# A decoder layer on one core: another order of the loop's steps and of the first transfers

### What does this kernel compute?

```python
x = x + attn(_layernorm(x))            # 32 heads; queries and keys live in 4 latent numbers a head
x = x + cross(_layernorm(x), ctx)      # against ctx_1024, 128 columns a sequence
x = x + ffn(_layernorm(x))             # 512 x 512 weight plus 8 weighted LoRA products
# attn:
C_q = x @ Wq_d + bq_d ; C_kv = x @ Wkv_d + bkv_d
q = (C_q @ W_qk + b_qk).reshape(b, s, 32, 4)
attn = softmax(einsum('bqhd,bkd->bhqk', q, C_kv) / 2)
out = einsum('bhqk,bkhd->bqhd', attn, (C_kv @ Wv_u + bv_u).reshape(b, s, 32, 16)) ; return out @ Wo + bo
```

### What was edited?

In the loop TensorE does `p1_qc` ahead of the second half of `p3_scores`, `p1_cT` ahead of its first half, and `p2_scores` of the next pair ahead of `p3_out`. ScalarE copies the queries' parts ahead of the exponential of the first half, and centres x1 at the start of the next step. VectorE takes the next pair's maximum ahead of `p3_x1`. At the front the second pair's transfers are issued once the first's turned x has landed, the output weights' once the first's x has landed, and the feed-forward and cross weights' once the first queries have been stored; `p0_load(1, 1)` moves behind the second queries' store. The fill of `qst` goes from GpSimd to VectorE, and the mean over the latent weights is a sum on VectorE and one product in place of four.

```diff
...
         wup = front[:, DC * 32:DC * 32 + P + LAT]
         blat = front[:, DC * 32 + P + LAT:FRONT]
+        wsum = sb("wsum", [P, 32])
         wlatc = sb("wlatc", [P, DC, 32])
         qb = sb("qb", [P, P + LAT])
...
             sp.dma_start(front[:], io["front"]).then_inc(s["ld_front"], 16)
+            sp.dma_start(xin[0][:], x_d[0:P, :]).then_inc(ld_x[0], 16)
+            sp.wait_ge(ld_t[0], 16)
+            sp.nop(nofuse=True)
             sp.dma_start(xT[1][:].rearrange("p c t -> p (c t)"), xT_d[P:2 * P, :]).then_inc(ld_t[1], 16)
             sp.dma_start(xin[1][:], x_d[P:2 * P, :]).then_inc(ld_x[1], 16)
...
                 p0_load(1, 0)
                 p1_out(0, 0)
-                p0_load(1, 1)
                 p1_in(0, 0)
                 sp.dma_start(bo[:], io["L0_attn_bo"].rearrange("(a n) -> a n", a=1).broadcast_to([P, D])).then_inc(s["ld_bo"], 16)
                 p2_load(0, 0)
                 p1_out(0, 1)
+                p0_load(1, 1)
                 p1_in(0, 1)
                 p1_out(1, 0)
...
                 p0_rstd(0, 0)
-                for u in range(2):
-                    nc.gpsimd.memset(qst[u][:].bitcast(mybir.dt.uint32), 0).then_inc(s["qst_zero"], 1)
                 p1_q(0, 0)
                 p1_values(0, 0)
...
         def _(act):
             act.dma_start(xT[0][:].rearrange("p c t -> p (c t)"), xT_d[0:P, :]).then_inc(ld_t[0], 16)
-            act.dma_start(xin[0][:], x_d[0:P, :]).then_inc(ld_x[0], 16)
-            act.dma_start(vbd[:].rearrange("p c h j -> p (c h j)"), io["value_blocks"]).then_inc(s["ld_wo"], 16)
-            act.dma_start(wo[:], io["L0_attn_Wo"].rearrange("(c p) n -> p c n", p=P)).then_inc(s["ld_wo"], 16)
+
+            def out_load():
+
+                act.wait_ge(ld_x[0], 16)
+                act.nop(nofuse=True)
+                act.dma_start(vbd[:].rearrange("p c h j -> p (c h j)"), io["value_blocks"]).then_inc(s["ld_wo"], 16)
+                act.dma_start(wo[:], io["L0_attn_Wo"].rearrange("(c p) n -> p c n", p=P)).then_inc(s["ld_wo"], 16)
             def ffn_load(k):
...
             def early():
+                out_load()
                 p1_lat(0, 0)
-                ffn_load(0)
                 p1_lat(0, 1)
-                cross_load()
                 p1_qT(0, 0)
                 p1_c(0, 0)
+                act.wait_ge(q_out[0], 16)
+                act.nop(nofuse=True)
+                ffn_load(0)
+                cross_load()
+                p1_qT(0, 1)
+                p1_c(0, 1)
                 ffn_load(1)
                 lora_load()
-                p1_qT(0, 1)
-                p1_c(0, 1)
                 p1_lat(1, 0)
                 p1_qT(1, 0)
...
                 p4_exp(0, 0, 1)
                 p4_weights(0, 0)
-                p3_center(0, 1)
             def step(r, n):
                 if n[1] is not None:
                     p1_lat(n[1], 1 - r)
+                if n[4] is not None:
+                    p3_center(n[4], r)
                 if n[4] is not None:
                     p4_gv(n[4], r)
...
                 if n[5] is not None:
                     p5_x2(n[5], 1 - r)
-                if n[3] is not None:
-                    p3_exp(n[3], 1 - r, 0)
                 if n[1] is not None:
                     p1_qT(n[1], 1 - r)
                 if n[1] is not None:
                     p1_c(n[1], 1 - r)
+                if n[3] is not None:
+                    p3_exp(n[3], 1 - r, 0)
                 if n[2] is not None:
                     p2_max(n[2], r)
...
                 if n[4] is not None:
                     p4_weights(n[4], r)
-                if n[3] is not None:
-                    p3_center(n[3], 1 - r)
             early()
...
             def center_latents():
+                dve.wait_ge(s["ld_front"], 16)
+                nc.vector.tensor_reduce(wsum[:], wlat.rearrange("p c k -> p k c"), AX_X, ALU.add).then_inc(s["wsum"], 1)
                 dve.wait_ge(s["mean_ps"], 1)
-                dve.wait_ge(s["ld_front"], 16)
                 nc.vector.tensor_tensor(wlatc[:], wlat, M[1][:, 0:32].unsqueeze(1).broadcast_to([P, DC, 32]), ALU.subtract)\
                     .then_inc(s["wlatc"], 1)
...
                 halves()
+                for u in range(2):
+                    nc.vector.memset(qst[u][:].bitcast(mybir.dt.uint32), 0).then_inc(s["qst_zero"], 1)
                 center_latents()
                 p0_norm(0, 0)
...
                 if n[4] is not None and not final(n[4], r):
                     p4_rmat(n[4], r)
+                if n[1] is not None:
+                    p2_max(n[1], 1 - r, 1)
                 if n[3] is not None:
                     p3_x1(n[3], 1 - r)
-                if n[1] is not None:
-                    p2_max(n[1], 1 - r, 1)
                 if n[4] is not None and not final(n[4], r):
                     p4_x2(n[4], r)
...
                 pe.wait_ge(s["ld_front"], 16)
-                for c in range(DC):
-                    ins = mm(M[1][:, 0:32], mean512[:], wlat[:, c], start=(c == 0), stop=(c == DC - 1))
-                ins.then_inc(s["mean_ps"], 1)
+                pe.wait_ge(s["wsum"], 1)
+                mm(M[1][:, 0:32], mean512[:], wsum[:], start=True, stop=True).then_inc(s["mean_ps"], 1)
             def query_bias():
...
                 if n[4] is not None:
                     p4_gv(n[4], r)
+                if n[1] is not None:
+                    p1_qc(n[1], 1 - r)
                 if n[3] is not None:
                     p3_scores(n[3], 1 - r, 1)
-                if n[1] is not None:
-                    p1_qc(n[1], 1 - r)
                 if n[2] is not None:
                     p2_scores(n[2], r, 0)
...
                     p5_ffn(n[5], 1 - r, 3)
                     return
+                if n[1] is not None:
+                    p1_cT(n[1], 1 - r)
                 if n[3] is not None and n[2] is not None:
                     p3_scores(n[3], 1 - r, 0)
-                if n[1] is not None:
-                    p1_cT(n[1], 1 - r)
                 ends = n[5] is not None and last(n[5], 1 - r)
                 if ends:
...
                 if n[4] is not None:
                     p4_turn(n[4], r, 1)
+                if n[1] is not None:
+                    p2_scores(n[1], 1 - r, 1)
                 if n[3] is not None:
                     p3_out(n[3], 1 - r)
-                if n[1] is not None:
-                    p2_scores(n[1], 1 - r, 1)
                 if n[4] is not None:
                     p4_skip(n[4], r)
...
```

More of the change, by code:

```diff
@@ L167, in decoder @@
         names = """ld_front ld_wo ld_cross ld_bo ld_lora ld_fw0 ld_fw1 ld_fb zeros qst_zero halves masks1 identf ident
-        mean_ps wlatc qb_ps qb xw_ps xw mout_ps mout cvec4_ps cvec4 cvec_ps cvec
+        wsum mean_ps wlatc qb_ps qb xw_ps xw mout_ps mout cvec4_ps cvec4 cvec_ps cvec
         lbT wst wmv wneg wc wT_ps wT
```

### What did one profiled run look like?

The page is one execution under the profiler, slowest core; times in us unless marked ns, Lnnn a source line. Parts: engine busy times, 40 slices in busy tenths (PEclk is TensorE's granted clock), DMA queues, the critical chain, the costliest instruction groups (busy, mean ns, idle before and its releaser), DMA issues.

```text
span 289.4 us, 7772 instructions
## 1 busy us (share of the span) xinstructions
PE 263.5 (91%) x2534; PEld 159.0 (55%) x2534; DVE 191.4 (66%) x409; ACT 145.1 (50%) x350; POOL 122.7 (42%) x326
## 2 busy tenths in 40 slices
PE   6759888799999999999999999999999999989796
PEld 5324554565647474646464656556474746454554
DVE  2637636685959596777777686959595957646543
ACT  1114355664655646555637273656546465554350
POOL 2742442352635445362727171726354443422122
PEclk9995999999999999999999999999999999999999
DMA  7875622304243342525151514133332222010002
GB/s 252 310 243 116 181 72 47 136 25 143 76 105 113 75 143 52 168 44 165 37 178 26 164 48 154 48 103 112 97 118 61 84 58 87 8 48 0 36 2 72
DMA packets 30599, 29.02 MB, mean 100 GB/s; under 512 B 17040, under 2 KB 19472, under 8 KB 30576
## 3 DMA queue, kind: packets, MB, share of 16 engines
q1 hardware_dynamic: 26336, 24.00, 27.9%
q10 hardware_dynamic: 4240, 4.72, 4.8%
HBM read 22.55 MB, written 6.16 MB: 99 GB/s over the span
## 4 chain that ended last, share of the span: by engine, by line
PE 61%; DVE 20%; issue 8%; ACT 7%; DMA 1%; POOL 1%; DVEq 1%; ACTq 0%; POOLq 0%
PE bank L1315 19%; DVE mx L869 8%; PE bank L1231 6%; PE bank L1200 6%; PE wide L1184 3%; DVE x L901 3%; PE wide L1265 3%; DVE st L903 3%; PE bank L1207 2%; PE bank L1221 2%; PE bank L1080 2%; PE wide L1252 2%; PE wide L1294 2%; ACT p L631 2%; PE bank L1279 2%
## 5 line engine op out<-in xcount | busy, mean ns | idle before, releaser
L1315 PE MATMUL bank<-weff,x2T 128*128 128x512 f32 x120 | 61.3, 613 | 0.8 <-ACT x2s L690 0.8
L393 POOL TENSOR_TENSOR ve<-mv,epsc 128x1 f32<-128x1 f32 x48 | 9.2, 192 | 98.3 <-DVE mv L908 93.5
L631 ACT ACTIVATE p<-wide,zero 128x1024 f32<-128x1024 f32 x32 | 35.9, 1123 | 16.0 <-PE wide L1184 16.0
L869 DVE TENSOR_REDUCE mx<-wide 128x16 f32<-128x1024 f32 x32 | 38.9, 1220 | 3.2 <-PE wide L1157 3.0
L659 ACT ACTIVATE ex<-wide,nmx 128x128 f32<-128x128 f32 x128 | 34.5, 376 | 1.6 <-POOL nmx L469 1.5
L669 ACT ACTIVATE x1c<-x,nmean 128x512 f32<-128x512 f32 x16 | 11.6, 722 | 44.7 <-POOL nmean L462 44.7
L1315 PEld LDWEIGHTS bank<-weff,x2T 128*128 128x128 f32 x120 | 19.3, 190 | 20.3 <-issue 18.9
L395 POOL TENSOR_TENSOR rs<-ve,mhalf 128x1 f32<-128x1 f32 x48 | 26.4, 551 | 3.8
L901 DVE TENSOR_TENSOR x<-bank,x0b 128x512 f32<-128x512 f32 x16 | 11.1, 692 | 24.3 <-PE bank L1231 24.3
L484 POOL TENSOR_TENSOR x2b<-x2s,fbias 128x512 f32<-128x512 f32 x16 | 20.4, 1277 | 6.2 <-ACT x2s L690 6.2
L915 DVE TENSOR_REDUCE mx<-wide 128x8 f32<-128x1024 f32 x16 | 19.6, 1224 | 5.3 <-PE wide L1252 5.2
(11 more groups left out here) (141 smaller groups left out, 486.6 us busy)
## 6 DMA issues: line engine op xcount, KB each, us to landing
qst<-q_scr SPq DMA_DIRECT2D x96, 48.0 KB
x0b<-in_x SPq DMA_DIRECT2D x16, 256.0 KB, 3.2
xT<-in_x_turned SPq DMA_DIRECT2D x15, 256.0 KB, 3.0
xin<-in_x SPq DMA_DIRECT2D x15, 256.0 KB, 2.9
out_y<-y SPq DMA_DIRECT2D x15, 256.0 KB, 2.0
q_scr<-qpart SPq DMA_DIRECT2D x16, 96.0 KB, 2.0
wo<-in_L_attn_Wo ACTq DMA_DIRECT2D x1, 1024.0 KB, 7.4
fw<-in_L_ffn_W ACTq DMA_DIRECT2D x2, 512.0 KB, 4.2
```

The source lines that it names most:

```text
L631: nc.scalar.activation(p0[:, cols], W[k][:], ACT.Exp, bias=zero[:], scale=float(LAT) ** -0.5).then_inc(s[f"e0_{k}"], 1)
L869: nc.vector.tensor_reduce(mx0[u][:, :, half], W[k][:].rearrange("p (b h c) -> p b h c", b=2, c=S), AX_X, ALU.max)\
L1315: ins = mm(M[3][:, 0:D], x2T[u][:, c, :], weff[:, c], start=(c == 0), stop=(c == DC - 1))
```

### What were the times without the change?

| what | before |
| --- | --- |
| median of 3 runs | 291.77 us (291.54 to 292.6) |
| the profiled execution, and its span | 291.19 us, 289.4 us |
| busy share: TensorE (PE), VectorE (DVE), ScalarE (ACT), GpSimd (POOL) | 91%, 66%, 50%, 42% |
| chain that ended last: PE, DVE, issue, ACT | 61%, 20%, 8%, 7% |
| granted TensorE clock, mean | 0.988 |
| PE busy of 30 us, 0 to 30 / 30 to 60 / 150 to 180 | 21.34 / 24.95 / 29.11 us |
| one step of the loop (softmax scores at 154.41 and 169.81) | 15.40 us |
| in that step: queries' loads issued from / next scores for the maximum begin | 158.72 / 163.04 us |
| queries' store, issue to landing: median, longest of 16 | 2.0, 4.9 us |
| first query copied by ACT / wo issued / fw issued | 12.30 / 2.15 / 7.11 and 12.31 us |

### What did the forecast say?

TensorE was taken to set the loop's pace, at 15.40 us a step. Gains of 4.3 us in the loop and 4.2 us at the front sum to 8.5 us: 291.77 - 8.5 = 283.3 us, range 278.5 to 288.5.

### Did it help?

The edit cost 2.4% of the run time.

The kernel became slower: 298.79 us against 291.65 us, a ratio of 1.0235 with a 95% interval of 1.0192 to 1.0277 (medians of four runs each). The profiled execution of after took 297.01 us with a span of 295.2 us.

What follows compares the result with a forecast made beforehand.

Steps and rivals of the forecast that it cites:

- 4.2 us at the front: Front: first scores about 4.9 us sooner from store, mean and cast, of which 4.2 us counted at the end.
- 4.3 us in the loop: Loop: 0.33 us a step saved on TensorE over some 13 steps, 4.3 us.
- a quiet store took 2.0 us elsewhere: 2.9 us less: Front: the queries' store, issued at 12.86 with loads only at 17.81 behind bulk transfers, would take 2.9 us less.
- weights now come later, so I count 4.2 us: Front: with TensorE's other work and later weights, 4.2 us of the 4.9 us gain remains at the end.
- The shorter mean and cast: Front: one product replaces the mean's 1.91 us row, 1.0 us less; the cast of 1.28 us falls to 0.23, 1.0 less.
- 0.45 us a step ... I take 0.33 us a step: Loop: TensorE's waits before softmax scores and output product hold 0.45 us a step; filling them saves 0.33.
- the moved scores want their queries 1.3 us sooner and get them 1 us sooner: Loop: moved scores want queries some 1.3 us earlier; query loads gain about 1 us, copied ahead of the exponential.
- the way to the other side: Late query loads cost TensorE 0.4 us in each of 13 steps, weights undo the front's gain: about 297 us; slower 0.07.

### Why was the prediction wrong?

The main cause of the outcome is the holding back of transfers at the front. With the whole change but without the holds the kernel took 295.18 us, 0.95% above before, against 298.79 us and 2.35% with them: 3.6 us by the medians, 4.1 us by the ratios, of a loss of 7 us. The remaining 0.95% is not divided: the loop's new order alone took 293.26 us, 0.16% above before, and the new front without holds 293.34 us, 0.37% above, and neither can be told from no change. So neither half brought any of its forecast gain.

The forecast was 283.3 us from two gains, 4.2 us at the front and 4.3 us in the loop. Both failed.

**The front: "a quiet store took 2.0 us elsewhere: 2.9 us less" and "weights now come later, so I count 4.2 us".** The forecast sent the queries' store (the transfer that every score waits for) through empty transfers, so that the first scores come 4.9 us sooner, and counted the late weights and TensorE's other work as a cost of 0.7 us. Both steps failed. The store was not quiet: Wo, issued at 5.11 us instead of 2.15 us, was still coming in, and the store issued at 11.59 us let the loads start at 15.40 us. The late weights were not cheap: in TensorE's program Wo's products stand ahead of the second and third pair's queries, and it stood 3.83 us for Wo. The first scores came at 21.95 us, when 17 us had been forecast, and the first output product at 47.28 us instead of 44.73 us. When Wo alone was freed in the front, the store was quiet and its loads followed it in 2.05 us, but the weights freed by the same store were issued 0.01 us ahead of the queries' loads, and the scores began 6.09 us after the last load's issue where it had been 1.71 us: the time taken from the store was given back at the loads. That kernel took 0.68% more than before, the front alone with all holds 1.48%.

What the forecast did not see is that the held weights have to come in through the same front. Before, the transfers were full from about 2.6 us to 12 us and 4.21 MB had come by 15 us; with the holds it was 3.12 MB. But the amount alone does not decide. With Wo free and the other weights held it was 3.12 MB too, and the first output product began at 46.27 us; with Wo held and the others free it was 3.92 MB, and it began at 47.92 us. In these runs it also counts which load is late and which engine's program stands behind it. Freeing only the feed-forward, cross and LoRA weights gave nothing (296.57 us), for TensorE still stood 3.21 us for Wo and the store then took 8.1 us. The shorter mean and cast were forecast to bring the first queries 2.0 us sooner, and the store was issued 1.27 us sooner. Without holds this brought no time: with the loop of before the store, issued at 11.13 us, took 6.7 us, and the queries' loads started at 17.96 us, as late as before (17.81 us).

**The loop: "0.45 us a step ... I take 0.33 us a step".** The forecast was to fill two short waits of TensorE and to gain most of what they held. The two waits did nearly vanish. The failed step is that a wait filled on the busiest engine is a wait saved. The energy products need a row of work on the other engines: output product, x1 on VectorE, its centring and `g` on ScalarE, the exponential, and only then the energy products. The timeline of the whole change shows one such row (start us, us), and below it stand its two ends in a step before:

```profile
166.27 1.13 PE L1241 MATMUL bank<-mout,ctxT 128*128 128x512 f32 x2
...
167.61 0.68 DVE L910 TENSOR_TENSOR x<-bank,x0b 128x512 f32<-128x512 f32 x1
...
170.65 0.72 ACT L675 ACTIVATE x1c<-x,nmean 128x512 f32<-128x512 f32 x1 [0.52 <-POOL nmean L466]
...
171.67 1.12 ACT L637 ACTIVATE p<-wide,zero 128x1024 f32<-128x1024 f32 x1
...
172.85 1.16 PE L1262 MATMUL wide<-g,x1c 64*128 64x128 f32 x16 [0.81 <-ACT p L637]
```

```profile
162.01 1.10 PE L1231 MATMUL bank<-mout,ctxT 128*128 128x512 f32 x2 [0.18 <-ACT ctxT L640]
...
168.43 1.16 PE L1252 MATMUL wide<-g,x1c 64*128 64x128 f32 x16
```

From the output product to the energy products it is 6.58 us here, and 6.42 us in a step before. Before, TensorE had 0.41 us of scores to do in that stretch; the change moved them out in front of it, so by this timeline TensorE arrived early and waited 0.81 us for the exponential. Alone, the loop's order took 293.26 us, 0.16% above before and not to be told from it; its energy products waited 9.2 us in 55 to 268 us, against 4.2 us at the two waits that it removed. Other orders of the same pieces were no better: with x1 put back ahead of the maximum the wait for the exponential fell from 9.2 to 0.3 us, but TensorE then waited for `x2T`, `pvn` and the queries' parts, and the kernel took 300.14 us; with the output product put back ahead of the scores as well it took 294.41 us. In each order that was tried, another row of work ended last.

**The queries' loads.** The forecast said that the moved scores want their queries 1.3 us sooner and get them 1 us sooner. Both sizes were right: in the whole change the scores begin 0.33 us ahead of the output product (165.94 and 166.27 us), where they came 1.03 us behind it before, and the loads are issued 4.38 us ahead of it (177.51 and 181.89 us) instead of 3.29 us. The 0.3 us that are missing were named as the way to the other side, but priced only in the unlikely case. In the loop alone the moved scores waited 2.6 us for their queries, in the whole change 4.3 us, and in the whole change without the holds 6.2 us. Why the waits are larger behind a changed front was not settled, and so the loop's share in the whole change is not either: the two parts alone add to 1.64%, the whole is 2.35%, and the intervals leave room for that.

### What carries over to other kernels?

A transfer held back to make room for an urgent small one pays only if the transfers are not the limit of that stretch; look at their busy slices, and ask which engine's program stands behind the held load. What frees the held loads should not be the event that issues the next urgent transfer: here the scores then began 6.09 us after the last load's issue instead of 1.71 us. In a loop whose engines are tuned to each other, price a reordering by the whole row of work from one product to the next on all engines; filling a short wait on the busiest engine gains nothing where that row decides. Orders of two engines that belong together have to be moved together.

### What did the runs show of the hardware?

The queries' store of 96 KB took longer beside bulk transfers, though another engine had issued them. It took 2.0 us in the median of the loop, and 2.0 us at the front with Wo issued early and the other weights held; 3.7 us while Wo was coming in; and 8.1 us beside Wo and the other weights. Those are issued by ScalarE and the store by SyncE. The Trainium skill's page "DMA: Bandwidth & Descriptors", section "Issuing engines are not separate DMA queues", says that transfers from either engine run on the same 16 DMA engines and interleave; the 2.0 and 8.1 us agree with it.

Bulk transfers are not the only thing that stretches it. Single steps of the loop are slow where the front was changed, with the loop's old order too. In the front alone one step took 15.97 us and the store in it 3.1 us; in the front with Wo free one took 16.31 us and the store 3.6 us. The transfers were mostly empty in those stretches (54 to 62 GB/s). What stretched the stores there is open. Nor is a slow store all of it: in the whole change without the holds three steps took 16.59 to 17.06 us, and no store from 60 to 270 us took more than 2.0 us. There TensorE's wait of 1.94 us for the queries' loads was followed by 3.4 us at a granted clock of 1.2 GHz, in the step of 17.06 us.
